# Feed-forward weights mixed a block at a time: TensorE mixes one block of W1, VectorE three, and the first layer runs block by block over four units

## The chip, the cores and the metric

The kernel runs on the 8 NeuronCores of one Trainium2 chip. Each core has five engines with queues of their own, which meet only through semaphores: TensorE (matrix products, into PSUM), VectorE, ScalarE, GpSimd and SyncE (which here only starts transfers). Two cores share one of four images: both compute the whole attention part of that image, and each computes half of its tokens in the feed-forward part.

The metric is the device time of the slowest core in microseconds (us). Times inside an execution are counted from the first instruction of the core's span.

## The reference, cut to what matters

An image of 224x224 is cut into 56x56 patches, which with a class token make 3137 tokens of 128 numbers. After an attention block (a gated delta rule, computed in chunks of 128 tokens) comes a feed-forward layer whose weights depend on the image: a gate of eight numbers `g`, a mean over all tokens, mixes eight "task vectors" into the weights. All of it is in 32-bit floats.

```python
gh = relu(x @ gfc1_w.T + gfc1_b)
g = (gh @ gfc2_w.T + gfc2_b).mean(axis=1)              # 8 numbers an image
W1m = W1 + einsum('be,efd->bfd', g, tv_W1)             # 512 x 128
b1m = b1 + g @ tv_b1
W2m = W2 + einsum('be,edf->bdf', g, tv_W2)             # 128 x 512
b2m = b2 + g @ tv_b2
h = relu(einsum('bsd,bfd->bsf', x, W1m) + b1m)
out = einsum('bsf,bdf->bsd', h, W2m) + b2m
res = x + out
return (res - mean(res)) * rsqrt(var(res) + 1e-5) * lng + lnb
```

Since `g` is a mean over all tokens, no product of the feed-forward part can start before the attention part has gone through its last token.

## The kernel before, in words

Everything is written out by hand: each engine has one function with its instructions in their order, and semaphores (`wait_ge`, `then_inc`) tie the engines together. No scheduler changes that order. The attention part fills the first 185 us or so. The change concerns what comes behind it, and what comes behind it starts when VectorE writes the gate values `g_all` and `g_T` (lines 1506 and 1507).

**Mixing the weights.** `W1` is held transposed in `w1T` as four blocks (`FB` = 4) of 128 columns, and the task vectors in `tv1` in the same way. VectorE mixes the blocks 0 and 1 (`HALF_FB` = 2) as one piece of 256 columns, in a chain of eight multiply-and-add instructions, one for each task vector, each waiting for the one before through `mix_step` (line 1513). It then mixes all of `W2` in the same manner, eight steps of 512 columns. TensorE mixes the blocks 2 and 3: ScalarE scales the identity by each gate value (`ident_g`, line 719), and eight products with `tv1` add up in PSUM (line 2119), upon a product that `start_half` has put there earlier, in the last turns of the attention part (line 1719, between idle products of line 1699 that only keep TensorE at work). ScalarE copies the sum into `w1T` (line 723). Between these, GpSimd mixes the bias `b1`, and TensorE and ScalarE make `b2mix`.

**The two layers.** A core's 13 chunks of tokens are taken in eight units (`UNIT_STARTS`): units 0 to 4 have two chunks (256 tokens), units 5 and 6 one, and unit 7 has one of 65 tokens. `hidden(u)` issues four first-layer products, one for each block of `w1T`, into four PSUM banks (line 2131). ScalarE applies bias and relu to each (line 732), and a bank is free again when that is done. `output(u)` adds up the second layer's products over the four blocks (line 2143). On the chip, a product of 32-bit floats shows as two passes, and so do its weight loads. TensorE's order is hidden 0, 1, 2, 3, output 0, 1, hidden 4, output 2, 3, 4, hidden 5, 6, output 5, hidden 7, output 6, 7.

**The end.** Before the first unit VectorE adds `b2mix` to the tokens that it keeps (`biased`, line 1519) and scales the rest of the skip connection (line 1094). For each unit it then adds `out` and tokens (`res`, line 1554), takes mean and variance (lines 1560 and 1566), adds epsilon (line 1569), and for the unit before it subtracts the mean (`centre`, line 1528) and scales (`finish`, line 1540), while GpSimd computes the inverse root (line 942). SyncE writes each finished unit out.

The functions that the change touches, with the line numbers of the profile:

## Time and profile before

| | |
|---|---|
| median of 3 runs | 220.83 us (220.16 to 220.84) |
| the profiled execution | 221.43 us |
| its slowest core, 5: first to last instruction | 219.7 us |
| the other cores | 216.9 to 218.8 us |
| TensorE busy | 207.9 us, 95% |
| VectorE busy | 179.9 us, 82% |
| ScalarE busy | 136.3 us, 62% |
| GpSimd busy | 94.0 us, 43% |

The busy shares are means over the whole span, and most of it is the attention part, which the change leaves alone but for one product. For the change the last 34 us count, and there the instructions in order of time are to be read, engine by engine. In such a row stand the start, the duration of the group from its first start to its last end, the engine, line and operation, what it writes and reads, and how many instructions are in the group; in brackets, how long the engine had been idle and what ended that. Durations of neighbours overlap a little, as an engine starts an instruction before the one ahead has quite ended. The start of the next group is therefore the better measure of how long one takes.

### The profile page before, as it was taken

To read this page: it belongs to the slowest core of one execution; us is meant where nothing else is said; L and a number is where in the kernel's file an instruction comes from. 1 tells how busy PE (TensorE), PEld (TensorE's weight loads), DVE (VectorE), ACT (ScalarE), POOL (GpSimd) and SP (SyncE) were. 2 spreads that over 40 slices of the span, in tenths; PEclk is the share of its full clock that TensorE was granted. 3 is DMA by queue.
4 is the path that set the end of the run, shared out by engine and by line. 5 is a ranking of instruction groups with operands and counts; after the bars stand their busy time and mean duration, and the time that the engine had idled before them with its cause. 6 is when DMAs were issued, how large, how long until landed. Compare 5 with 4: busy or idle time off the path is not lost.

```text
span 219.7 us, 9551 instructions; the slowest of 8 cores (216.9 to 219.7 us)
## 1 busy us (share of the span) xinstructions
PE 207.9 (95%) x3339; PEld 181.7 (83%) x3339; DVE 179.9 (82%) x842; ACT 136.3 (62%) x579; POOL 94.0 (43%) x255
## 2 busy tenths in 40 slices
PE   7989898999999999999999999999999998999990
PEld 6477586989998989999898989898877886889990
DVE  6466778787989899898989898999997746997795
ACT  2026674858587877768687877877667534593050
POOL 2633445453555627354555637362733521201232
PEclk9999999999999999999999999999999889999998
DMA  4566997000000000000000000000000000000111
GB/s 97 97 144 177 279 292 75 4 3 3 4 1 6 0 4 3 4 6 3 3 6 3 0 4 3 4 4 4 3 4 4 0 0 3 0 0 1 51 48 54
DMA packets 13900, 7.72 MB, mean 35 GB/s; under 512 B 5442, under 2 KB 12471, under 8 KB 13854
## 3 DMA queue, kind: packets, MB, share of 16 engines
q1 hardware_dynamic: 13600, 6.75, 12.7%
q8 instruction: 27, 0.44, 0.9%
q10 hardware_dynamic: 254, 0.37, 0.8%
q14 instruction: 19, 0.16, 0.3%
HBM read 6.30 MB, written 0.82 MB: 32 GB/s over the span
## 4 chain that ended last, share of the span: by engine, by line
PE 76%; issue 9%; POOL 5%; DVE 3%; DMA 2%; SPq 1%; ACT 1%; POOLq 0%; DVEq 0%; ACTq 0%
PE bank L1645 5%; PE bank L1622 4%; PE bank L1692 4%; PE bank L1693 4%; PE bank L2131 3%; PE bank L1658 3%; PE bank L1678 3%; PE bank L1672 3%; PE bank L1666 3%; PE bank L1853 3%; PE bank L1977 3%; PE bank L1741 3%; PE bank L1627 3%; PE bank L1684 3%; PE bank L1749 2%
## 5 line engine op out<-in xcount | busy, mean ns | idle before, releaser
L768 POOL TENSOR_TENSOR oscale<-ovar,half_neg 128x2 f32<-128x2 f32 (+1 forms) x13 | 9.0, 691 | 32.1 <-DVE ovar L1058 32.0
L1622 PE MATMUL bank<-Yd,Bm 32*32 32x32 f32 x800 | 16.7, 194 | 0.6 <-DVE Yd L1318 0.6
L1645 PE MATMUL bank<-Xd,newblk 32*32 32x32 f32 x800 | 16.5, 195 | 0.6 <-DVE newblk L1041 0.6
L1692 PE MATMUL bank<-SA,xs 128*128 128x256 f32 x50 | 15.8, 400 | 0.0
L1693 PE MATMUL bank<-SB,xs 128*128 128x256 f32 x50 | 15.8, 399 | 0.0
L497 ACT COPY xs<-xs 51x259 f32<-51x259 f32 (+1 forms) x13 | 5.2, 398 | 17.1 <-DVE xs L1207 17.1
L1645 PEld LDWEIGHTS bank<-Xd,newblk 32*32 32x32 f32 x800 | 11.1, 106 | 5.2 <-DVE newblk L1041 1.4
L942 POOL TENSOR_TENSOR frs<-fve,half_neg 128x2 f32<-128x2 f32 (+2 forms) x8 | 5.2, 648 | 23.6 <-DVE fve L1569 23.6
L1080 DVE SCALAR_TENSOR_TENSOR state<-state,gsl,bank 128x128 f32<-128x128 f32 x25 | 8.5, 340 | 8.3 <-PE bank L1678 8.1
L1622 PEld LDWEIGHTS bank<-Yd,Bm 32*32 32x32 f32 x800 | 11.5, 105 | 4.5 <-DVE Yd L1318 1.0
L820 POOL TENSOR_TENSOR expo<-euler,logit 128x4 f32<-128x4 f32 x13 | 13.2, 1017 | 4.1 <-ACT logit L524 4.1
L864 POOL COPY Y<-Yd 32x64 f32<-32x64 f32 (+1 forms) x26 | 5.9, 228 | 20.5 <-DVE Yd L1052 20.0
L1052 DVE STREAM_TRANSPOSE Yd<-Xd 128x64 f32<-128x64 f32 (+1 forms) x52 | 12.6, 243 | 1.8
L1041 DVE TENSOR_TENSOR newblk<-bank,masks 128x64 f32<-128x64 f32 (+1 forms) x52 | 11.1, 213 | 2.2 <-PE bank L1622 1.5
L878 POOL COPY X<-Xd 32x64 f32<-32x64 f32 (+1 forms) x52 | 11.8, 227 | 2.4
L2131 PE MATMUL bank<-kept,w1T 128*128 x64 | 12.2, 342 | 0.0
L732 ACT ACTIVATE hid<-bank,b1mix 128x256 f32<-128x256 f32 (+1 forms) x16 | 6.3, 447 | 8.9 <-PE bank L2131 8.9
L2131 PEld LDWEIGHTS bank<-kept,w1T 128*128 128x128 f32 x64 | 10.4, 190 | 1.3 <-issue 0.3
L1693 PEld LDWEIGHTS bank<-SB,xs 128*128 128x128 f32 x50 | 10.1, 202 | 1.5
L1050 DVE TENSOR_TENSOR Xd<-bank,Xd 128x64 f32<-128x64 f32 (+1 forms) x52 | 11.1, 213 | 0.2
L559 ACT ACTIVATE vt<-kvg,vshift,knorm 128x128 f32<-128x128 f32 x25 | 10.8, 478 | 0.0
L469 ACT COPY ogT<-bank 128x256 f32<-128x256 f32 (+1 forms) x13 | 4.7, 364 | 9.6 <-PE bank L1735 9.6
(222 smaller groups left out, 744.7 us busy)
## 6 DMA issues: line engine op xcount, KB each, us to landing
tv<-in_L_ffn_tv_W_dram SPq DMA_DIRECT2D x16, 256.0 KB
out_dram<-y SPq DMA_DIRECT2D x5, 128.0 KB, 1.8
xt<-in_x_dram SPq DMA_DIRECT2D x1, 331.5 KB
rhs_all<-in_projections_dram ACTq DMA_DIRECT2D x1, 257.0 KB
w1nat<-in_L_ffn_W_dram SPq DMA_DIRECT2D x1, 256.0 KB
w2nat<-in_L_ffn_W_dram SPq DMA_DIRECT2D x1, 256.0 KB
xt<-in_x_dram SPq DMA_DIRECT2D x1, 204.0 KB
cwA<-in_taps_dram SPq DMA_DIRECT2D x2, 96.0 KB
```

The lines of the kernel that those rows point to most:

```text
L559: ins = nc.scalar.activation(vt[jj % 2][:, b, :], kvg[jj % 5][:, b, D:2 * D], ACT.Identity, bias=vshift[:, b:b + 1], scale=knorm[jj % 3][: ...
L768: nc.gpsimd.tensor_tensor(oscale[:, 0:n], ovar[:, 0:n], half_neg[:, 0:n], ALU.pow).then_inc(oscale_ready, 1)
L820: nc.gpsimd.tensor_tensor(expo[:, :], euler[:, :], logit[:, :], ALU.pow).then_inc(expo_ready, 1)
L878: ins = nc.gpsimd.tensor_copy(X[jj % 2][sub(r), 0:n, sub(r)], Xd[jj % 3][sub(r), 0:n, :])
L1041: nc.vector.tensor_tensor(newblk[k][:, 0:n, :], split(blk, n, SUB), masks32[:, MASKED.index(k), :].unsqueeze(1).broadcast_to([D, n, SUB]), ...
L1050: nc.vector.tensor_tensor(Xd[s % 3][:, 0:n, :], split(level_ps(k)[1], n, SUB), Xd[s % 3][:, 0:n, :], ALU.add).then_inc(X_of, 1)
L1052: nc.vector.transpose(flat(Yd[s % 3][:, 0:n, :]), flat(Xd[s % 3][:, 0:n, :])).then_inc(Y_of, 1)
L1622: ins = mm(blk[sub(r), b], Bm[s % 3][sub(r), b, sub(r)], Yd[s % 3][sub(r), b, :], start=True, stop=True)
L1645: ins = mm(xps[sub(r), b], newblk[k][sub(r), b, :], Xd[s % 3][sub(r), b, :], start=True, stop=True)
L1692: mm(t, xs[f % 2][:, now:now + C], SA[:, 0:256], start=True, stop=False)
L1693: return mm(t, xs[f % 2][:, before:before + C], SB[:, 0:256], start=False, stop=True)
L2131: mm(hid_bank(k)[:, 0:n * w], w1T[:, k, :], flat(hnT_kept[:, bass.ds(first[0] + UNIT_STARTS[u], n), 0:w]), start=True, stop=True).then_inc ...
```

## The change

TensorE mixes only block 3 (`PE_BLOCK`), VectorE the blocks 0, 1 and 2: first 0 and 1 in turn, task vector by task vector, so that two chains of 128-column steps interleave, then block 2 in a chain by itself, then `W2` as before. The first layer is no longer issued unit by unit: `pieces` lists (unit, block) pairs, block 3 for the units 0 to 3, then block 0 for these four, block 1, block 2, and after that the units 4 to 7 with their four blocks each. ScalarE's relus follow the same list, and piece p uses bank p modulo 4. All pieces of units 0 to 6 are issued ahead of output(0); unit 7's stand between output(4) and output(5). So that all the hidden values can be kept at once, each unit has a home of its own in tiles that the attention part has left (`kvg`, `kT`, `qT`, `kd`), and ScalarE's waits for `out_ps` are gone. The work of the end on VectorE is unchanged.

```diff
-HALF_FB = FB // 2
+WIDE_UNITS = 4
+PE_BLOCK = FB - 1
...
-        hid_tiles = [sbs(FB, "hid", [D, 2 * UNIT * C]), [t[:, :, :].rearrange("p b c -> p (b c)")[:, 0:2 * UNIT * C] for t in kvg[0:FB]]]
-        hid = [[t[:, half * UNIT * C:(half + 1) * UNIT * C] for t in tiles] for tiles in hid_tiles for half in range(2)]
+        hid_own = sbs(FB, "hid", [D, 2 * UNIT * C])
+        hid_homes = [(hid_own, 0), (hid_own, 1), (kvg, 0), (kvg, 1), (kvg, 2), (kT, 0), (qT, 0), (kd, 0)]
...
-        def hid_bank(k):
-            return bank[(0, 1, 4, 5)[k]]
+        pieces = [(u, k) for k in (PE_BLOCK, 0, 1, 2) for u in range(WIDE_UNITS)] + [(u, k) for u in range(WIDE_UNITS, UNITS) for k in range(FB)]
+        def piece(u, k):
+            return pieces.index((u, k))
+        def hid_bank(p):
+            return bank[(0, 1, 4, 5)[p % 4]]
...
-            nc.scalar.copy(w1T[:, HALF_FB:FB, :], split(bank[2][:, HALF_FB * D:FB * D], HALF_FB, D)).then_inc(w1_kept, 1)
+            nc.scalar.copy(w1T[:, PE_BLOCK, :], bank[2][:, at(PE_BLOCK)]).then_inc(w1_kept, 1)
...
-                    if k == 0:
-                        need(act, out_ps, u - 3)
...
-            for k, (t, tv, start, blocks) in enumerate([(w1T, tv1, w1nat, slice(0, HALF_FB)), (w2T, tv2, w2nat, slice(0, FB))]):
-                for e in range(NE):
+            for e in range(NE):
+                for k in (0, 1):
                     if e > 0:
-                        dve.wait_ge(mix_step, NE * k + e)
...
+                        dve.wait_ge(mix_step, 2 * (e - 1) + k + 1)
+                    mixed(w1T, tv1, w1nat, slice(k, k + 1), e).then_inc(mix_step, 1)
+            for e in range(NE):
+                if e > 0:
+                    dve.wait_ge(mix_step, 2 * NE + e)
+                mixed(w1T, tv1, w1nat, slice(2, 3), e).then_inc(mix_step, 1)
+            for e in range(NE):
+                if e > 0:
+                    dve.wait_ge(mix_step, 3 * NE + e)
+                mixed(w2T, tv2, w2nat, slice(0, FB), e).then_inc(mix_step, 1)
...
-                mm(half1, ident[:, :], flat(w1nat[:, HALF_FB:FB, :]), start=True, stop=False)
+                mm(pe_block, ident[:, :], w1nat[:, PE_BLOCK, :], start=True, stop=False)
...
-                ins = mm(half1, ident_g[:, e, :], flat(tv1[:, e, HALF_FB:FB, :]), start=False, stop=(e == NE - 1))
+                ins = mm(pe_block, ident_g[:, e, :], tv1[:, e, PE_BLOCK, :], start=False, stop=(e == NE - 1))
...
+            def hidden(p):
+                u, k = pieces[p]
+                if u == 0 and k in (0, 1):
+                    pe.wait_ge(mix_step, 2 * NE - 1 + k)
+                if (u, k) == (0, PE_BLOCK):
+                    pe.wait_ge(w1_kept, 1)
+                if (u, k) == (0, 2):
+                    pe.wait_ge(mix_step, 3 * NE)
+                need(pe, hid_ready, p - 3)
...
-            for u in (0, 1, 2, 3):
-                hidden(u)
+            for p in range(piece(6, FB - 1) + 1):
+                hidden(p)
             output(0)
             output(1)
-            hidden(4)
             output(2)
             output(3)
             output(4)
-            hidden(5)
-            hidden(6)
+            for k in range(FB):
+                hidden(piece(7, k))
             output(5)
-            hidden(7)
             output(6)
             output(7)
```

Here is VectorE's queue before, from the gate values to the end of the mixing; in a row stand the line, the operation, what it writes and reads, its shape and its waits.

```order
L1513 SCALAR_TENSOR_TENSOR w1T<-tv1,g_all,w1nat 128x256 [waits g_ready]
L1513 SCALAR_TENSOR_TENSOR w1T<-tv1,g_all,w1T 128x256 [waits mix_step] x7
L1513 SCALAR_TENSOR_TENSOR w2T<-tv2,g_all,w2nat 128x512
L1513 SCALAR_TENSOR_TENSOR w2T<-tv2,g_all,w2T 128x512 [waits mix_step] x7
L1519 ISA [waits b2_ready]
L1519 TENSOR_TENSOR kept<-kept,b2mix 128x512
```

VectorE's queue after the change, at the same place (the mixing is now line 1515, `biased` line 1535):

```order
L1515 SCALAR_TENSOR_TENSOR w1T<-tv1,g_all,w1nat 128x128 [waits g_ready]
L1515 SCALAR_TENSOR_TENSOR w1T<-tv1,g_all,w1nat 128x128
L1515 SCALAR_TENSOR_TENSOR w1T<-tv1,g_all,w1T 128x128 [waits mix_step] x14
...
L1515 SCALAR_TENSOR_TENSOR w1T<-tv1,g_all,w1T 128x128 [waits mix_step] x7
L1515 SCALAR_TENSOR_TENSOR w2T<-tv2,g_all,w2nat 128x512
L1515 SCALAR_TENSOR_TENSOR w2T<-tv2,g_all,w2T 128x512 [waits mix_step] x7
L1535 ISA [waits b2_ready]
L1535 TENSOR_TENSOR kept<-kept,b2mix 128x512
```

The eight 256-column steps have become sixteen of 128 (the rows with `x14` and the two ahead of it), and eight more of 128 stand between them and `W2` (their first, which reads `w1nat`, is left out here as it reads like the second row); `W2`'s steps and all that follows keep their order.

TensorE's queue before, from the mixing products to the second unit's pieces (`L2131` is the first layer, `ISA` the instruction that sets a unit's address):

```order
L2119 MATMUL bank2<-tv1,ident_g 128x256 [waits ident_g_ready] x8
L2131 ISA [waits mix_step,ln_ready]
L2131 MATMUL bank0<-kept,w1T 128x256
L2131 MATMUL bank1<-kept,w1T 128x256
L2131 MATMUL bank4<-kept,w1T 128x256 [waits w1_kept]
L2131 MATMUL bank5<-kept,w1T 128x256
L2131 ISA [waits hid_ready]
```

TensorE's queue after the change, from the mixing products to the first piece of block 0 (the first layer is now `L2149`):

```order
L2135 MATMUL bank2<-tv1,ident_g 128x128 [waits ident_g_ready] x8
L2149 ISA [waits w1_kept,ln_ready]
L2149 MATMUL bank0<-kept,w1T 128x256
L2149 ISA
L2149 MATMUL bank1<-kept,w1T 128x256
...
L2149 MATMUL bank4<-kept,w1T 128x256
...
L2149 MATMUL bank5<-kept,w1T 128x256
L2149 MATMUL bank0<-kept,w1T 128x256 [waits hid_ready,mix_step]
```

The mixing products are half as wide, and the first piece waits for ScalarE's copy of block 3 (`w1_kept`) where it waited for VectorE's blocks 0 and 1 (`mix_step`); each of the first four pieces now has an `ISA` of its own ahead of it, since each belongs to another unit, and VectorE's block 0 is wanted at the fifth piece.

## Rows read from the trace of the kernel before

**Rows 1.** The chain of waits in order of time: start, us, what

```profile
190.89 7.05 PE bank L2131 x32
197.94 1.80 PE bank L2143 x16
```

**Rows 2.** Instructions in order of time, TensorE, from the mixing on

```profile
187.27 3.62 PE L2119 MATMUL bank<-tv,ident_g 128*128 128x256 f32 x16
190.77 7.17 PE L2131 MATMUL bank<-kept,w1T 128*128 x32
197.77 3.73 PE L2143 MATMUL bank<-w2T,hid 128*128 128x128 f32 x32
201.34 1.89 PE L2131 MATMUL bank<-kept,w1T 128*128 x8
...
203.07 3.73 PE L2143 MATMUL bank<-w2T,kvg 128*128 128x128 f32 x32
...
208.43 2.10 PE L2131 MATMUL bank<-kept,w1T 128*128 x16
...
210.37 1.06 PE L2143 MATMUL bank<-w2T,hid 128*128 128x128 f32 x8
```

**Rows 3.** Instructions in order of time, VectorE, the mixing and what follows

```profile
186.29 0.57 DVE L1513 SCALAR_TENSOR_TENSOR w1T<-tv,g_all,w1nat 128x256 f32<-128x256 f32 x1
186.89 3.61 DVE L1513 SCALAR_TENSOR_TENSOR w1T<-tv,g_all,w1T 128x256 f32<-128x256 f32 x7
190.42 0.75 DVE L1513 SCALAR_TENSOR_TENSOR w2T<-tv,g_all,w2nat 128x512 f32<-128x512 f32 x1
191.20 5.48 DVE L1513 SCALAR_TENSOR_TENSOR w2T<-tv,g_all,w2T 128x512 f32<-128x512 f32 x7
196.59 1.96 DVE L1519 TENSOR_TENSOR kept<-kept,b2mix 128x512 f32 x2
198.46 0.55 DVE L1094 TENSOR_TENSOR kept<-kept,lng_lnb 128x384 f32 x1
```

**Rows 4.** Instructions in order of time, ScalarE

```profile
186.29 2.45 ACT L719 ACTIVATE ident_g<-ident,g_all 128x128 f32<-128x128 f32 x8 [1.13 <-DVE g_T L1507]
188.64 0.24 ACT L721 COPY b2mix<-bank 128x128 f32<-128x128 f32 x1
190.92 0.37 ACT L723 COPY w1T<-bank 128x256 f32<-128x256 f32 x1 [2.04 <-PE bank L2119]
...
194.95 3.50 ACT L732 ACTIVATE kvg<-bank,b1mix 128x256 f32<-128x256 f32 x8
```

**Rows 5.** Instructions in order of time, VectorE, units 0 to 7

```profile
199.86 0.42 DVE L1554 TENSOR_TENSOR res<-bank,kept 128x256 f32<-128x256 f32 x1 [0.84 <-PE bank L2143]
...
201.68 0.42 DVE L1554 TENSOR_TENSOR res<-bank,kept 128x256 f32<-128x256 f32 x1 [0.39 <-PE bank L2143]
...
205.13 0.42 DVE L1554 TENSOR_TENSOR res<-bank,kept 128x256 f32<-128x256 f32 x1 [1.23 <-PE bank L2143]
...
207.39 0.42 DVE L1554 TENSOR_TENSOR res<-bank,kept 128x256 f32<-128x256 f32 x1
207.74 0.60 DVE L1528 SCALAR_TENSOR_TENSOR centred<-res,fmv,lng_lnb 128x128 f32<-128x128 f32 x2
208.26 0.48 DVE L1560 BATCH_NORM_STATS2 fst<-res 128x6 f32<-128x128 f32 x2
...
211.90 0.29 DVE L1554 TENSOR_TENSOR res<-bank,kept 128x128 f32<-128x128 f32 x1
...
217.39 0.35 DVE L1540 SCALAR_TENSOR_TENSOR y<-centred,frs,kept 65x128 f32<-65x128 f32 x1 [0.53 <-POOL frs L942]
```

**Rows 6.** Groups by line and shape: count, then busy us, mean ns of one

```profile
L1528 DVE SCALAR_TENSOR_TENSOR centred<-res,fmv,lng_lnb 128x128 f32<-128x128 f32 x12 | 3.7, 343 | 0.0
L1513 DVE SCALAR_TENSOR_TENSOR w1T<-tv,g_all,w1T 128x256 f32<-128x256 f32 x7 | 3.4, 485 | 0.2
```

**Rows 7.** Instructions in order of time, TensorE, behind the seeding product

```profile
180.02 0.33 PE L1735 MATMUL bank<-ident,og 128*128 128x128 f32 x1 [0.27 <-DVE og L1064]
```

More of the change, by code:

```diff
@@ L722, in _ @@
             act.wait_ge(w1_ps, 1)
-            nc.scalar.copy(w1T[:, HALF_FB:FB, :], split(bank[2][:, HALF_FB * D:FB * D], HALF_FB, D)).then_inc(w1_kept, 1)
+            nc.scalar.copy(w1T[:, PE_BLOCK, :], bank[2][:, at(PE_BLOCK)]).then_inc(w1_kept, 1)
             act.wait_ge(b1_ready, 1)
-            for u in range(UNITS):
+            for p, (u, k) in enumerate(pieces):
                 w = len(unit_slots(u)) * C if u < UNITS - 1 else LAST
-                for k in range(FB):
-                    act.wait_ge(hid_ps, FB * u + k + 1)
-                    if k == 0:
-                        need(act, out_ps, u - 3)
-                    nc.scalar.activation(hid[u % 4][k][:, 0:w], hid_bank(k)[:, 0:w], ACT.Relu, bias=b1mix[:, k:k + 1]).then_inc(hid_ready, 1)
+                act.wait_ge(hid_ps, p + 1)
+                nc.scalar.activation(hid[u][k][:, 0:w], hid_bank(p)[:, 0:w], ACT.Relu, bias=b1mix[:, k:k + 1]).then_inc(hid_ready, 1)
         @block.gpsimd
@@ L1693, in keys_values @@
                 return mm(t, xs[f % 2][:, before:before + C], SB[:, 0:256], start=False, stop=True)
-            half1 = bank[2][:, HALF_FB * D:FB * D]
+            pe_block = bank[2][:, at(PE_BLOCK)]
             def idle_products(t, count):
@@ L2118, in _ @@
                 pe.wait_ge(ident_g_ready, e + 1)
[L2119 removed]
+                ins = mm(pe_block, ident_g[:, e, :], tv1[:, e, PE_BLOCK, :], start=False, stop=(e == NE - 1))
             ins.then_inc(w1_ps, 1)
             pe.wait_ge(ln_ready, 1)
[L2123 removed]
+            def hidden(p):
+                u, k = pieces[p]
                 n, w = len(unit_slots(u)), C if u < UNITS - 1 else LAST
[L2125 to L2131 removed]
+                if u == 0 and k in (0, 1):
[5 more added lines that the diff above has]
+                need(pe, hid_ready, p - 3)
+                mm(hid_bank(p)[:, 0:n * w], w1T[:, k, :], flat(hnT_kept[:, bass.ds(first[0] + UNIT_STARTS[u], n), 0:w]), start=True, stop=True).then_inc(hid_ps, 1)
             def output(u):
@@ L2135, in output @@
                 if u == 0:
[L2136 removed]
+                    pe.wait_ge(mix_step, 4 * NE)
                 need(pe, res_ready, u - 1)
@@ L2140, in output @@
                 for k in range(FB):
-                    pe.wait_ge(hid_ready, FB * u + k + 1)
+                    pe.wait_ge(hid_ready, piece(u, k) + 1)
                     for t in range(n):
-                        ins = mm(bank[(2, 7)[u % 2]][0:w, at(t)], hid[u % 4][k][:, t * C:t * C + w], w2T[:, k, :], start=(k == 0 and t == 0),
+                        ins = mm(bank[(2, 7)[u % 2]][0:w, at(t)], hid[u][k][:, t * C:t * C + w], w2T[:, k, :], start=(k == 0 and t == 0),
                                  stop=(k == FB - 1), skip_group_check=True)
                 ins.then_inc(out_ps, 1)
-            for u in (0, 1, 2, 3):
-                hidden(u)
+            for p in range(piece(6, FB - 1) + 1):
+                hidden(p)
             output(0)
             output(1)
-            hidden(4)
             output(2)
```

20 lines of the change are left out of this document (7 added, 13 removed).

## The prediction

> **What bounds the kernel now.** I read the chain of waits first, then the instructions in order of time of TensorE, VectorE and ScalarE from 186 us on, then the durations by shape. Everything the change touches begins when the gate values are there, at 186.29 us [rows 3], and the last result is written at 217.39 [rows 5]. The chain goes through TensorE: 32 passes of the first layer and 16 of output(0) stand on it one behind the other, and then VectorE's first residual [rows 1]. From 187.27 to 203.07 TensorE starts each group as the one before it ends: mixing 3.50 us, 16 pieces of the first layer 7.00, output(0) and output(1) 3.57, unit 4's four pieces 1.73 [rows 2]. VectorE is ahead of it in this stretch: W2 is mixed at 196.68 (191.20 + 5.48), while output(0) starts only at 197.77 [rows 2, 3]. So VectorE waits three times for TensorE's products, 0.84, 0.39 and 1.23 us, 2.46 together, before the residuals of units 0, 1 and 2. From unit 2 on (205.13) it waits for no product any more: unit 3 follows after 2.26 us (207.39) and unit 5 after 4.51 more (211.90), with no idle time named ahead of either [rows 5]. The end is therefore the start of unit 2's residual plus a fixed run of VectorE. The question is when res(2) starts.
>
> **TensorE's part of the change.** It keeps one block instead of two. Eight mixing products of 128 columns replace eight of 256. Output products have 128 columns and cost 0.223 each: 16 of them (32 passes) from 197.77 to 201.34 [rows 2]. Eight are 1.79 us, so from 187.27 the mixing issues until 189.06. It can't be fed faster than ScalarE scales the identities, which end at 188.74 (186.29 + 2.45), 0.1 us before the eighth product would start at 188.84 [rows 4]; so this does not bind. ScalarE then copies one block: it started 0.15 us after the mixing's end before (190.77 to 190.92), a 128x128 copy took 0.24 (b2mix), and for the way back to TensorE I add 0.05, an estimate: a third of that 0.15 [rows 2, 4]. The first piece then starts at 189.50 instead of 190.77, 1.27 us earlier. It now waits for ScalarE's copy, and every other piece is queued behind it; that pause of 0.45 is in the sum.
>
> What follows is longer. All pieces of units 0 to 6 now stand ahead of output(0): 7.00 for units 0 to 3, 1.73 for unit 4, and 1.94 for the eight narrow pieces of units 5 and 6 (208.43 to 210.37) [rows 2]. That is 10.67, so output(0) could start at 200.17, 2.40 us later than now. A new address for each of the first four pieces adds three register instructions; such instructions already stand ahead of units 1 to 3, where 16 pieces still take 7.00, so I price them at nothing; the cover is the piece in flight (0.44 us). ScalarE's 24 relus move with their pieces. Eight wide ones took 3.50, 0.44 each, at TensorE's own pace, and a bank comes round only every fourth piece, so they hold nothing up [rows 4]. SyncE's and GpSimd's instructions stay where they are.
>
> The seeding product of the block (line 1719) is half as wide as well, worth some 0.22 us by the output products' price. Idle products follow it, and behind them TensorE sits 0.27 us until VectorE's gated output is there, at 180.02; so this gives nothing, and 0.22 if that wait were not real [rows 7].
>
> **VectorE's part.** Two blocks as one 256-column chain become two interleaved chains of 128 columns, and a third chain is new. The 256-column steps took 0.485 each, and the seven of them with W2's start behind took 3.53 (186.89 to 190.42); with an undelayed last step of 0.485 - 0.08 that leaves 0.52 for a step that waits for the one before, 0.04 over its duration [rows 3, 6]. A 128-column instruction of this kind takes 0.343. Two that don't need each other start 0.26 apart: the pair of 0.60 at 207.74 is 0.26 + 0.34, and the next instruction, which carries a satisfied wait, also starts 0.08 before that pair ends, at 208.26 [rows 5, 6]. Interleaved steps wait for the step before last, which by then is done. So the two chains cost 16 x 0.26 = 4.16, and 0.08 more as the first step ran longer (0.57 against 0.485): 190.53, about where W2 started before.
>
> Block 2 is a chain by itself: 7 x (0.343 + 0.04) + 0.26 = 2.94, until 193.47. TensorE wants it after twelve pieces, at 189.50 + 12 x 0.4375 = 194.75, so that wait is covered by 1.2 us; blocks 0 and 1, ready by 190.55, are wanted at 191.25 and 193.00. W2 takes 6.17 as before (190.42 to 196.59), now until 199.64, and its last step is done at 199.73. Output(0) at 200.17 doesn't wait for it, but the cover has fallen from 1.09 us to 0.44. The bias and the shift take 2.42 (196.59 to 198.46 + 0.55) and end at 202.06 [rows 3].
>
> **The sum.** The first residual starts 2.09 us behind output(0)'s start (197.77 to 199.86): 202.26, just after VectorE is free. The second starts 3.91 behind it (201.68): 204.08; VectorE alone would have been ready at about 203.7 (before, it was ready for the second at 201.68 - 0.39 = 201.29, 1.43 after the first). For the third, TensorE needs 1.79 more, 205.87, and VectorE 2.26 from the second: 206.34. Now VectorE is last. Against 205.13 that is +1.21 us: of the 2.46 us of waiting some 0.55 stays (0.20 and 0.35), so 1.9 are taken away and about 3.1 of added VectorE work put in (2.94, and 0.11 for the interleaving). What follows is unchanged, so the profiled execution's 221.43 (span 219.7 and 1.7 around it) becomes 222.64. The median of the three runs shown is 220.83, 0.60 below the profiled one; with the same +1.21 it becomes 222.04, and I predict 222.0.
>
> **Bounds.** The trace shows no chain of two interleaved mixing steps. By streaming alone, (0.75 - 0.485)/256 a column [rows 3, 6], a 128-column step would be 0.13; serial it would be 0.38. I take 0.26, from the pair of the same shape. With 0.13 the time hardly moves, because TensorE is last up to the second residual. The narrow pieces could run at the 0.223 of output products instead of 0.2425, 0.15 us less. So the low end of the sum is about +1.05. The high end is the first rival's +2.8.
>
> Two steps of 0.343 start 0.26 apart in the rows [rows 5, 6]. The Trainium skill (VectorE: DVE Perf Modes, "The DRAIN you can't avoid") says that after each VectorE operation the pipe is flushed before the next one starts, unless that next one is not held; and under "Rules for kernel authors" it advises to keep the number of chained operations down rather than the semaphores. If these steps are held, by that rule the two chains cost 16 x 0.38 instead of 16 x 0.26. The pairs in the trace speak against it, but they are not this pair of chains.
>
> **Rivals.** First, interleaved steps don't overlap. Then 16 x 0.383 + 0.08 = 6.21 puts block 1's end at 192.50, block 2's at 195.44 and W2's last step at 201.70. TensorE waits 0.8 us before block 2 and then for W2; output(0) at 201.75 gives the second residual at 205.66, the third at 207.92, +2.8: 224.2 on the profiled execution, 223.6 on the median. For it: these steps carry waits, and dependent ones do run 0.04 apart. Against it: the pairs.
>
> Second, the tail is TensorE's and not VectorE's. Then the pieces of units 5 and 6, gone from between output(4) and output(5), shorten the end by their 1.94: 1.21 - 1.94 = -0.73, 220.1 on the median, faster. It would decide from unit 5's residual on. For it: TensorE is at work there too, at 208.43 and 210.37 [rows 2]. Against it: VectorE's residuals from unit 3 on have no idle time for a product ahead of them [rows 5].
>
> Third, both sides of the stage are cheaper than their rows: pieces that keep one block of weights four times in a row run at 0.41, and interleaved steps at 0.20, nearer to streaming. The 20 wide pieces then save 0.55 and the narrow ones 0.15, output(0) starts at 199.47, W2 is done at 198.77, and unit 2 comes 0.70 earlier than forecast: +0.5, 221.3 on the median, no change that can be told. One alone doesn't do it: with the steps at 0.26, W2 holds output(0) at 199.78, +0.8. Against it: 256 columns in 0.4375 are already twice the 0.223 of 128, so streaming seems to set this rate [rows 2].
>
> **How the numbers follow.** Forecast 0.71 (its own range 221.6 to 222.7: +1.05 to +1.6, and 0.3 for the runs' spread of 0.7); first rival 0.14; second 0.06; third 0.09. In 0.02 of the forecast's share the runs' spread hides the loss. A measurement of this kernel can't tell a change of under 0.3%, 0.66 us. So faster 0.06, no change 0.11, slower 0.83. The range 221.2 to 223.5 leaves out the second rival and about half of the first, some 0.13 in all.
>
> **What would show it.** Right: first piece near 189.5, W2's last step near 199.7, output(0) near 200.2 with hardly a wait ahead, residuals near 202.3, 204.1 and 206.3, and the 2.26 spacing kept. Wrong: 128-column steps 0.38 apart (first rival), units 5 to 7 closer together than before (second), 16 first pieces in under 6.6 us (third). If output(0) waits clearly for W2, VectorE's steps are what I mis-sized.

## The result, and the profile after

The changed kernel took 223.42 us (median of four runs, 221.92 to 224.19), the kernel before 220.84 in the same rounds (220.16 to 221.58). The ratio is 1.010, 95% interval 1.0054 to 1.0145: slower, by 1.2 to 3.2 us. The forecast was 222.0, +1.2, with a range of 221.2 to 223.5; the direction is right, the time lies inside the range and near its upper end, and the interval just reaches down to the forecast. Medians here and below are over all executions of a run; ratios and their intervals leave out executions in the slower state, in which one die is over 1% behind at a lower clock or the time is over 1.5% above the kernel's fastest.

The profiled execution took 222.85 us (before 221.43); its slowest core is core 4 with a span of 221.1. To compare cores and kernels I count from T0, the start of VectorE's first mixing step, and call "stage" the time from T0 to the start of the last y. In the profile before, the stage is 31.10 us on all eight cores; after, 32.67 on all eight: **+1.57 us**. T0 itself, averaged over the cores, is 184.71 before and 184.58 after, so what stands ahead of the mixing is not slower.

The first row is the page's busy time. Then come VectorE, TensorE and ScalarE of core 4 in order of time, in the columns of the rows before (T0 is 186.18 here, 186.29 there).

```profile
PE 205.1 (93%) x3339; PEld 179.2 (81%) x3339; DVE 183.2 (83%) x858; ACT 136.2 (62%) x579; POOL 93.5 (42%) x255
...
186.18 0.73 DVE L1515 SCALAR_TENSOR_TENSOR w1T<-tv,g_all,w1nat 128x128 f32<-128x128 f32 x2
186.83 3.80 DVE L1515 SCALAR_TENSOR_TENSOR w1T<-tv,g_all,w1T 128x128 f32<-128x128 f32 x14
190.56 0.33 DVE L1515 SCALAR_TENSOR_TENSOR w1T<-tv,g_all,w1nat 128x128 f32<-128x128 f32 x1
...
193.52 0.75 DVE L1515 SCALAR_TENSOR_TENSOR w2T<-tv,g_all,w2nat 128x512 f32<-128x512 f32 x1
194.31 5.48 DVE L1515 SCALAR_TENSOR_TENSOR w2T<-tv,g_all,w2T 128x512 f32<-128x512 f32 x7
199.70 1.96 DVE L1535 TENSOR_TENSOR kept<-kept,b2mix 128x512 f32 x2
201.57 0.55 DVE L1099 TENSOR_TENSOR kept<-kept,lng_lnb 128x384 f32 x1
202.64 0.42 DVE L1570 TENSOR_TENSOR res<-bank,kept 128x256 f32<-128x256 f32 x1 [0.52 <-PE bank L2161]
...
204.46 0.42 DVE L1570 TENSOR_TENSOR res<-bank,kept 128x256 f32<-128x256 f32 x1 [0.39 <-PE bank L2161]
...
206.59 0.42 DVE L1570 TENSOR_TENSOR res<-bank,kept 128x256 f32<-128x256 f32 x1
...
208.85 0.42 DVE L1570 TENSOR_TENSOR res<-bank,kept 128x256 f32<-128x256 f32 x1
...
187.16 2.01 PE L2135 MATMUL bank<-tv,ident_g 128*128 128x128 f32 x16
189.74 10.98 PE L2149 MATMUL bank<-kept,w1T 128*128 x56 [0.57 <-ACT w1T L731]
200.55 3.74 PE L2161 MATMUL bank<-w2T,hid 128*128 128x128 f32 x32
...
189.20 0.27 ACT L731 COPY w1T<-bank 128x128 f32<-128x128 f32 x1 [0.43 <-PE bank L2135]
```

Read against [rows 2, 3, 5]: TensorE works less in all and VectorE more. VectorE reaches W2 at T0+7.34 (193.52) where it reached it at T0+4.13: 3.21 us of work were put in. Its three waits of 0.84, 0.39 and 1.23 have become 0.52, 0.39 and none: 1.55 are gone. The step from unit 1's residual to unit 2's takes 2.13 where 2.22 were work before (3.45 less the wait of 1.23). 3.21 - 1.55 - 0.09 = 1.57, the whole of the stage's loss. From unit 2 on the spacing is 2.26 again (206.59 to 208.85) with no wait, so the loss reaches the end undiminished. Output(0) starts with no wait for W2 named.

The interval holds both this 1.57 and the 2.58 between the medians, so the difference of the two isn't established. It is the subject of the second group of experiments.

### The profile page after: what moved, and what is told of

Its sections match the earlier page's. It is cut to its first block, busy times and chain, and to the rows that moved or that the text cites. A ratio compares the mean times of both kernels' runs of the same rounds, so it can differ in the third digit from the quotient of the medians.

```text
span 221.1 us, 9566 instructions; the slowest of 8 cores (218.3 to 221.1 us)
## 1 busy us (share of the span) xinstructions
PE 205.1 (93%) x3339; PEld 179.2 (81%) x3339; DVE 183.2 (83%) x858; ACT 136.2 (62%) x579; POOL 93.5 (42%) x255
## 4 chain that ended last, share of the span: by engine, by line
PE 76%; issue 9%; POOL 5%; DVE 3%; DMA 2%; SPq 1%; ACT 1%; POOLq 0%; DVEq 0%; ACTq 0%
PE bank L1661 5%; PE bank L2149 5%; PE bank L1638 4%; PE bank L1708 4%; PE bank L1709 4%; PE bank L1694 3%; PE bank L1674 3%; PE bank L1688 3%; PE bank L1682 3%; PE bank L1869 3%; PE bank L1757 3%; PE bank L1643 3%; PE bank L1700 3%; PE bank L1993 2%; PE bank L1765 2%
## 5 line engine op out<-in xcount | busy, mean ns | idle before, releaser
L2149 PE MATMUL bank<-kept,w1T 128*128 x64 | 12.0, 344 | 0.6 <-ACT w1T L731 0.6
L2149 PEld LDWEIGHTS bank<-kept,w1T 128*128 128x128 f32 x64 | 10.6, 190 | 1.9 <-issue 0.8
L636 ACT ACTIVATE relu_h<-bank,gfc_bc 128x128 f32<-128x128 f32 (+1 forms) x25 | 8.9, 363 | 2.7 <-PE bank L1993 2.7
L497 ACT ACTIVATE cdecay<-decay,cneg 128x128 f32<-128x128 f32 x25 | 8.7, 394 | 2.9 <-issue 2.5
```

Of the source, the lines that this page charges most:

```text
L2149: mm(hid_bank(p)[:, 0:n * w], w1T[:, k, :], flat(hnT_kept[:, bass.ds(first[0] + UNIT_STARTS[u], n), 0:w]), start=True, stop=True).then_inc ...
```

## Experiments on the split and its order

**The changed kernel again,** nothing edited.

> The changed kernel once more, against the kernel before. In the profiled executions the stage from VectorE's first mixing step to its last result takes 31.10 us before and 32.67 after, +1.57, while the medians of four runs lie 2.58 apart. Theory (the loss is all in this stage, the rest is the spread of the attention part from run to run): the medians close up to +1.3 to +1.9 us, and the stage takes 32.6 to 32.7 on every core. Rival (the change also slows what stands ahead of the stage, by about 1.0 us): the medians stay +2.3 to +2.9 apart, and the mean start of the first mixing step over the cores, 184.7 before, is 185.5 or later.

224.34 us (six runs), ratio 1.011 (1.0059 to 1.0164). The stage is 32.66 to 32.68 on cores 2 to 7, as in the first profile, and 34.2 and 34.4 on cores 0 and 1, of which below. A ratio of 1.011 is some 2.5 us, so the gap did not close to the expected 1.3 to 1.9. Nor does what stands ahead take longer: T0, averaged over the cores, is 184.76, where the rival wanted 185.5 or later.

**Interleaving undone:** three chains of 128 columns one behind the other.

```
-            for e in range(NE):
-                for k in (0, 1):
+            for k in (0, 1, 2):
+                for e in range(NE):
...
-                        dve.wait_ge(mix_step, 2 * (e - 1) + k + 1)
+                        dve.wait_ge(mix_step, NE * k + e)
```

> The changed kernel with blocks 0, 1 and 2 mixed one after the other, each a chain of eight 128-column steps. Theory: 24 steps 0.374 apart take 8.98 us instead of 7.34, W2 is done 1.6 later, at 15.2 us from the first step, and TensorE, ready at about 14.6, now waits for it; the stage takes 33.4 to 33.7, +0.8 to +1.0. The chain of waits runs through VectorE's mixing. Rival (steps with waits never overlap, interleaved or not): the steps keep their 0.26 to 0.27 spacing or the stage stays at 32.7.

224.79 us, ratio 1.012 (1.0088 to 1.0155); the stage is 33.72 and 33.73 on the two cores with full clock. VectorE of core 6:

```profile
189.35 0.43 DVE L1515 SCALAR_TENSOR_TENSOR w1T<-tv,g_all,w1nat 128x128 f32<-128x128 f32 x1
...
192.41 0.35 DVE L1515 SCALAR_TENSOR_TENSOR w1T<-tv,g_all,w1nat 128x128 f32<-128x128 f32 x1
...
195.39 0.35 DVE L1515 SCALAR_TENSOR_TENSOR w1T<-tv,g_all,w1nat 128x128 f32<-128x128 f32 x1
...
198.36 0.75 DVE L1515 SCALAR_TENSOR_TENSOR w2T<-tv,g_all,w2nat 128x512 f32<-128x512 f32 x1
```

A chain of eight dependent steps takes 2.98, 0.37 each on average; the sixteen interleaved ones took 4.38 (186.18 to 190.56), 0.27 each. So the first rival describes this kernel, not the change: interleaving does overlap. W2 now starts at T0+9.01, 1.67 later. VectorE's waits ahead of the first two residuals, 0.52 and 0.39 in the change, are none and 0.26 here: they take up 0.65, which leaves 1.02, and the stage loses 1.06. That is what a path of VectorE should do.

**Blocks 0 and 1 as one chain of 256 columns,** as in the kernel before.

```
-                for k in (0, 1):
-                    if e > 0:
-                        dve.wait_ge(mix_step, 2 * (e - 1) + k + 1)
-                    mixed(w1T, tv1, w1nat, slice(k, k + 1), e).then_inc(mix_step, 1)
+                if e > 0:
+                    dve.wait_ge(mix_step, 2 * e)
+                mixed(w1T, tv1, w1nat, slice(0, 2), e).then_inc(mix_step, 2)
```

> The changed kernel with the blocks 0 and 1 mixed as one chain of eight 256-column steps, as before the change, then block 2 and W2. Theory: the 16 interleaved steps took 4.38 us and eight wide ones take 4.13, so W2 is done 0.25 us earlier, which TensorE doesn't wait for; the stage stays at 32.6 to 32.7. Rival (having block 0 earlier matters to TensorE): TensorE waits ahead of block 0's first piece and the stage gets longer by 0.2 us or more.

223.47 us, ratio 1.0065 (1.0024 to 1.0107); stage 32.60 on six cores. The first wide step and the first of block 2 on VectorE, core 2:

```profile
183.13 0.50 DVE L1515 SCALAR_TENSOR_TENSOR w1T<-tv,g_all,w1nat 128x256 f32<-128x256 f32 x1
...
187.69 0.34 DVE L1515 SCALAR_TENSOR_TENSOR w1T<-tv,g_all,w1nat 128x128 f32<-128x128 f32 x1
```

The eight wide steps take 4.56 here, against 4.13 in the kernel before and 4.38 for the sixteen interleaved ones. So W2 starts 0.19 later than in the change, not 0.25 earlier as expected. The steps are no longer than before (0.48 to 0.51), but they start some 0.59 apart instead of 0.52: in this run an instruction of its own that waits for the semaphore stands ahead of each. What brings it there is not shown; each step here adds 2 to `mix_step` where it added 1. Nor are the 0.07 that the stage is shorter a gain. They are in T0, which comes 0.38 behind the gate values here (the start of their instruction) and 0.31 to 0.32 in the change; from the gate values to the last y both take 32.97 to 32.99. So interleaving neither costs nor saves time at the end, as TensorE is last up to the second residual. Of the 3.21 us more on VectorE, block 2's chain is 2.96 (190.56 to 193.52 in the change).

**Units 5 and 6 moved back behind output(4).**

```
-            for p in range(piece(6, FB - 1) + 1):
+            for p in range(piece(4, FB - 1) + 1):
...
-            for k in range(FB):
-                hidden(piece(7, k))
+            for p in range(piece(5, 0), piece(7, FB - 1) + 1):
+                hidden(p)
```

> The changed kernel, but the pieces of units 5 and 6 stand behind output(4) again, as before the change. Theory (TensorE is last up to the second residual because 24 pieces stand ahead of output(0), and VectorE's W2 is close behind): TensorE could start output(0) 12.3 us after the first mixing step, but W2 is done only at 13.6, so output(0) starts at 13.7 instead of 14.4, and the stage takes 31.9 to 32.1 instead of 32.67: 0.6 to 0.7 us gained, no more, with VectorE's mixing now the bound. Rival (TensorE alone is the bound): output(0) at 12.4 and 1.9 us gained. Rival (the tail needs these pieces early): no gain, and waits for products ahead of the residuals of units 5 and 6.

225.01 us, ratio 1.014 (1.0083 to 1.0203). In the profile two cores fell to a lower clock and take 34.7; on the other six the stage is 32.44. VectorE's residuals of units 0 to 2 and 4 to 5, core 0 (T0 185.44):

```profile
201.41 0.42 DVE L1570 TENSOR_TENSOR res<-bank,kept 128x256 f32<-128x256 f32 x1
...
203.10 0.42 DVE L1570 TENSOR_TENSOR res<-bank,kept 128x256 f32<-128x256 f32 x1 [0.26 <-PE bank L2161]
...
205.23 0.42 DVE L1570 TENSOR_TENSOR res<-bank,kept 128x256 f32<-128x256 f32 x1
...
209.76 0.42 DVE L1570 TENSOR_TENSOR res<-bank,kept 128x256 f32<-128x256 f32 x1
...
212.40 0.29 DVE L1570 TENSOR_TENSOR res<-bank,kept 128x128 f32<-128x128 f32 x1 [0.42 <-PE bank L2161]
```

Unit 2 starts at T0+19.79, 0.6 earlier than in the change, as expected. At unit 5 VectorE then waits 0.42 for its product: the eight narrow pieces now stand directly ahead of output(5). So two thirds of the gain are given back, and the stage misses the expected 31.9 to 32.1. A tail of TensorE's, as the second rival had it, appears at this one place and with this size; the changed kernel and the kernel before have no wait there. Unit 0 now starts at once behind the shift (no wait at 201.41), and unit 1 waits 0.26. So of the change's 1.57, some 0.6 come from the narrow pieces that it puts ahead of output(0). At unit 2 0.95 stays against the kernel before (T0+18.84), and it is VectorE's but for the wait of 0.26.

**The same, with units 5, 6 and 7 each one output ahead of their own.**

```
+            output(3)
+            unit(5)
+            output(4)
+            unit(6)
+            output(5)
+            unit(7)
```

> The changed kernel with only units 0 to 4 ahead of output(0), and the pieces of units 5, 6 and 7 each one output ahead of their own. If VectorE's three mixed blocks are the cost that stays, whatever TensorE's order, unit 0's residual starts at T0+15.9 and from unit 1 on every residual follows when VectorE is free, 2.13 to 2.26 us apart: stage 32.0 to 32.1, still 0.9 to 1.0 over the kernel before. If the loss is a matter of the pieces' order, the stage comes to 31.5 or less. A core whose clock falls takes up to 2 us more.

223.03 us, ratio 1.0094 (1.0066 to 1.0122). All eight cores of the profile have a clock of 0.81 from about T0+9 on and a stage of 33.71, so the expected 32.0 to 32.1 was not seen and this run doesn't decide.

**Address instructions ahead of the wait.** Four small products with the same operand stand in for two idle ones, so that the addresses of the first four pieces are set up early.

```
-            idle_products(bank[6], AHEAD[1])
+            idle_products(bank[6], AHEAD[1] - 2)
+            for u in range(WIDE_UNITS):
+                mm(split(bank[6], UNIT, 32), ident[:, :], hnT_kept[:, bass.ds(first[0] + UNIT_STARTS[u], UNIT), 0:32], start=True, stop=True)
```

> The changed kernel, where four short idle products ahead of the mixing (in place of two longer ones) read the tokens of units 0 to 3, so that the instructions that set these addresses stand ahead of the wait for ScalarE's copy and not behind it. Theory (0.27 us pass between the copy's end and the first piece, and 0.2 of them are the address instruction): the first piece starts 0.07 us behind the copy, 3.34 to 3.38 us into the stage instead of 3.56, and the stage of an undisturbed core takes 32.4 to 32.5 instead of 32.67. Rival (0.27 is what a semaphore from ScalarE to TensorE costs here): the first piece stays at 3.5 or later.

226.24 us, two runs; all eight cores fall to 0.81, so its time says nothing. Its order of time on core 3 (T0 186.34), TensorE and then ScalarE's copy:

```profile
186.77 1.10 PE L2134 MATMUL bank<-kept,ident 128*128 x8
187.71 2.00 PE L2137 MATMUL bank<-tv,ident_g 128*128 128x128 f32 x16
190.16 2.18 PE L2151 MATMUL bank<-kept,w1T 128*128 x9 [0.45 <-ACT w1T L731]
...
189.75 0.27 ACT L731 COPY w1T<-bank 128x128 f32<-128x128 f32 x1 [0.82 <-PE bank L2137]
```

From the copy's end (190.02) to the first piece are 0.14 us, against 0.27 in the change (189.47 to 189.74). So about half of that gap goes away when the address instructions no longer stand behind the wait. The stand-ins take 1.10 where the idle products took 0.71, and with them the mixing starts 0.39 later: the first piece comes at T0+3.82, not at the expected 3.34 to 3.38.

**Block 2 given to GpSimd,** with the variants of the runs here for the rest: one chain for blocks 0 and 1, addresses early as above, TensorE's pauses filled as in a run below, and the pieces of units 4 to 7 spread between the outputs.

```
+            terms = tv1[:, :, 2, :]
+            nc.gpsimd.tensor_tensor(terms, terms, g_all[:, :].unsqueeze(2).broadcast_to([D, NE, D]), ALU.mult).then_inc(pool_mix, 1)
+            for i, half in enumerate((4, 2, 1)):
+                pool.wait_ge(pool_mix, i + 1)
+                nc.gpsimd.tensor_tensor(terms[:, 0:half, :], terms[:, 0:half, :], terms[:, half:2 * half, :], ALU.add).then_inc(pool_mix, 1)
```

> A version meant to be faster than both: TensorE mixes block 3, GpSimd block 2 (one product of 1024 columns and four additions, behind its b1), VectorE blocks 0 and 1 as one chain and W2 as before the change. Four blocks for units 0 to 3, output(0) to (2), one piece of unit 4, output(3), its other three, output(4), then units 5 to 7; addresses ahead and pauses filled as in the two kernels above. Theory (the loss comes from VectorE's third block and from pieces put ahead of output(0)): W2 is done at 10.4 us into the stage as before, output(0) starts at 10.4 to 10.8 instead of 14.4, the third residual at 16.6 to 16.9, and the stage takes 29.0 to 29.5, 1.6 to 2.1 less than before the change. Rival (GpSimd's reads slow VectorE's steps, which share memory with it, or it is too slow itself): VectorE's 256-column steps take over 0.55 while GpSimd works, or TensorE waits for block 2 beyond 8.8 us, and the stage stays above 30.5.

222.66 us, ratio 1.0017 (0.9968 to 1.0065), and a stage of 33.05 on every core instead of 29.0 to 29.5. First VectorE's third to fifth step of the chain behind its start, here, then the group of all seven in the run with one chain, both core 2 (count, busy us, mean ns), and then GpSimd and TensorE here:

```profile
187.65 2.08 DVE L1524 SCALAR_TENSOR_TENSOR w1T<-tv,g_all,w1T 128x256 f32<-128x256 f32 x1
189.83 1.31 DVE L1524 SCALAR_TENSOR_TENSOR w1T<-tv,g_all,w1T 128x256 f32<-128x256 f32 x1
191.25 0.76 DVE L1524 SCALAR_TENSOR_TENSOR w1T<-tv,g_all,w1T 128x256 f32<-128x256 f32 x1
```

```profile
L1515 DVE SCALAR_TENSOR_TENSOR w1T<-tv,g_all,w1T 128x256 f32<-128x256 f32 x7 | 3.4, 488 | 0.7
```

```profile
187.56 1.89 POOL L945 TENSOR_TENSOR tv<-tv,g_all 128x1024 f32<-128x1024 f32 x1
189.53 2.79 POOL L948 TENSOR_TENSOR tv<-tv 128x512 f32<-128x512 f32 x3
192.40 0.52 POOL L950 TENSOR_TENSOR w1T<-tv,w1nat 128x128 f32<-128x128 f32 x1
...
193.25 5.45 PE L2156 MATMUL bank<-kept,w1T 128*128 x24 [1.69 <-DVE w1T L1524]
```

VectorE's seven steps take 875 ns on average instead of 488, but not each: the three beside GpSimd's product of 1024 columns and its first two additions take 2.08, 1.31 and 0.76 us, the other four 0.48 to 0.51. Together that is 2.7 us more, nearly the 2.96 of block 2's chain, and TensorE waits 1.69 for it all. W2's steps, which run after GpSimd is done, are not longer (752 ns in both). The Trainium skill (SBUF — State Buffer, "Who interferes with whom") says that a VectorE instruction with two SBUF inputs contends with a GpSimd instruction that reads SBUF, over a shared pair of ports that it calls an exclusive lock. The three long steps agree; the step of 192.11, beside GpSimd's last addition, took 0.49 all the same. Both runs have the waiting instruction ahead of each step.

The longer stage has a second cause: VectorE waits 0.55 and 0.64 for products ahead of the units 4 and 6, where the spread pieces stand. And the time doesn't follow the stage here: 1.95 us more are 0.9%, outside the interval, and the spans, averaged over cores and executions, are 1.21 longer (219.94 against 218.73). How often the clock falls, of which below, differs between the two.

## Experiments on TensorE's clock

Each line of the next views is a stretch of time: start and end, its length, then busy us (and instructions) of TensorE, its weight loads, VectorE, ScalarE and GpSimd, the granted clock as a share of the full one, and the DMA's share and rate. They are cores 0 and 4 of the changed kernel's second profile, which have the same T0 (183.36); under each stand TensorE's pieces and its first output.

```profile
188.00:192.00 4.00, 4.00 (x21) 3.51 (x20) 3.72 (x10) 4.00 (x11) 0.00 (x0) 1.00 0.00 0
192.00:196.00 4.00, 4.00 (x17) 3.43 (x16) 3.82 (x6) 3.69 (x9) 0.00 (x0) 0.84 0.00 0
196.00:206.00 10.00, 10.00 (x74) 9.90 (x74) 7.36 (x24) 3.11 (x10) 1.21 (x2) 0.81 0.01 2
...
186.92 11.85 PE L2149 MATMUL bank<-kept,w1T 128*128 x56 [0.57 <-ACT w1T L731]
198.59 1.64 PE L2161 MATMUL bank<-w2T,hid 128*128 128x128 f32 x11
```

```profile
192.00:196.00 4.00, 4.00 (x22) 3.56 (x21) 3.82 (x6) 4.00 (x11) 0.00 (x0) 1.00 0.00 0
196.00:206.00 10.00, 10.00 (x89) 9.85 (x88) 8.87 (x31) 2.41 (x9) 1.41 (x2) 1.00 0.05 15
...
186.92 10.98 PE L2149 MATMUL bank<-kept,w1T 128*128 x56 [0.57 <-ACT w1T L731]
197.74 2.51 PE L2161 MATMUL bank<-w2T,hid 128*128 128x128 f32 x21
```

The first piece starts at the same moment. Then core 0's clock goes to 0.81 of the full 2.4 GHz, while its TensorE has been busy without a break since 186.92; core 4 stays at 1.00. Output(0) comes 0.85 later, and the stage ends 1.55 later on core 0 and 1.74 on core 1. As the time of a run is that of its slowest core, a fall on any one of the eight can set it. The Trainium skill (TensorE: Matmul & The Clock Gate, "Seeing it yourself") tells of a limiter that takes a whole die to 13/16 of 2.4 GHz, 0.8125. The level agrees with the 0.81 here; the cores don't always, since here two cores of a die fell and two did not.

**Pauses filled.** TensorE pauses longer than before in two places: behind the half-wide seeding product (0.27 grew to 0.48) and, newly, ahead of the first piece (0.57). Here idle products bring the first back to 0.26 and fill the second.

```
-                keep_busy(stages, STEPS - 2, 4)
+                keep_busy(stages, STEPS - 2, 5)
...
+            idle_products(bank[6], 2)
```

> The changed kernel with TensorE's new pauses filled: two more idle products while it waits for ScalarE's copy of block 3 (0.45 of a 0.57 us pause), and one more behind the seeding product, which became half as wide. Of the profiled cores so far, the changed kernel shows 14 with a stage of 32.67 us at a granted clock of 1.00, and two of 34.2 and 34.4 on which the clock falls to 0.81 about 9 us into the stage. Theory (those falls come from the pauses that the change has put into TensorE's stream): no core falls to 0.81 inside the stage, all eight take 32.6 to 32.8, and the median comes to +1.4 to +1.9 us over the kernel before. Rival (the falls are the chip's and come whatever the kernel does): one to four of eight cores show 34 us or more again, and the median stays at +2.2 us or more.

223.39 us (12 runs), ratio 1.0038 (1.0011 to 1.0066). Cores 0 to 3 have a stage of 32.67, cores 4 to 7 one of 33.3. Core 4:

```profile
191.00:196.00 5.00, 5.00 (x26) 4.43 (x25) 4.79 (x7) 5.00 (x13) 0.00 (x0) 1.00 0.00 0
196.00:201.00 5.00, 5.00 (x39) 4.97 (x38) 3.86 (x7) 2.58 (x9) 0.00 (x0) 0.82 0.01 3
201.00:206.00 5.00, 5.00 (x47) 5.00 (x46) 4.41 (x21) 0.00 (x0) 1.40 (x2) 1.00 0.08 26
```

The falls are still there, though shorter, and the clock comes back to 1.00 while TensorE is busy all the time: so the pauses alone don't make them. The time is 0.85 us over the kernel before, less than the theory's 1.4 to 1.9 and the rival's 2.2. Whether filling the pauses helped the time is not shown, as the unfilled change was not timed on that chip.

**A pause put into the kernel before:** no idle products behind the seeding product.

```
-                keep_busy(stages, STEPS - 2, 4)
+                keep_busy(stages, STEPS - 2, 0)
```

> The kernel before the change, with the four idle products behind its seeding product left out, so that TensorE pauses some 0.9 us longer there and everything else is as it was. Theory (pauses of TensorE shortly ahead of the stage make its clock fall in the stage): on one core or more the granted clock falls to about 0.81 in the stage, which then takes 32.3 us or more instead of 31.10. Rival (the new order of pieces or the new tiles bring the falls): all eight cores keep 31.1 at a clock of 1.00.

223.33 us, one run. All eight cores fall from about T0+12 on, four of them for some 15 us (stage 33.1 to 33.2) and four for some 5 (31.7 to 31.8). Core 0:

```profile
191.00:196.00 5.00, 5.00 (x24) 4.39 (x24) 4.82 (x7) 5.00 (x13) 0.00 (x0) 1.00 0.00 0
196.00:201.00 5.00, 5.00 (x37) 4.92 (x36) 3.23 (x9) 1.33 (x4) 0.51 (x1) 0.86 0.01 2
201.00:206.00 5.00, 5.00 (x32) 4.68 (x32) 2.86 (x13) 1.90 (x4) 0.90 (x2) 0.81 0.10 30
```

So the old split falls too. One run can't show that the pause is the reason, and the kernel before in another order, shown below, falls on two cores without it.

**The kernel before, unchanged,** on the chip of the run with units 5 to 7 each one output ahead and of the next section's two.

> The kernel before, unchanged, profiled beside the others on their chip. Two theories on the falls of TensorE's granted clock to 0.81 inside the stage. If they come from what the change does to TensorE (its new pause, its new order), this kernel shows 1.00 on all eight cores from VectorE's first mixing step to the last output, with a stage of 31.10 us on each. If they come from the chip and only need TensorE to be at work, some cores fall here too and their stages take 31.7 to 33.2 us, as in the run of the kernel before without four idle products. Either way the undisturbed stage is 31.10.

221.92 us against 221.61 for the same kernel timed as the kernel before: ratio 0.996 (0.9918 to 1.0008). The stage is 31.09 to 31.10 on all eight cores, with a clock of 1.00 as long as TensorE works in it.

Counted over the profiles, cores whose clock falls to 0.81 inside the stage: the kernel before 0 of 8 twice, in the two new orders shown below 2 and 0, without the idle products 8; the changed kernel 0 and 2; one chain 2, units 5 and 6 moved 2, pauses filled 4, serial 6, units 5 to 7 each one output ahead and the early addresses 8 each; with GpSimd 0, although TensorE pauses 1.69 us there. Over the executions that the ratios use, the share of cores with a mean clock under 0.970 is 7 to 13% for the kernel before (three chips, 67 executions) and 3 and 6% in its new orders, 12% for the changed kernel's first four and 38% for its next six, and 29 to 34% for its relatives with a ratio but the one with GpSimd (1%). So falls are more frequent with this change, except in its first set, and neither a pause nor its absence settles where. Which property of the stream brings them stays open.

## A version that should beat both

The profile after had shown that VectorE's waits, 2.46 us in the kernel before, are what could be had. The 1.23 ahead of unit 2 is one of order: unit 4's four pieces stand ahead of output(2) [rows 2]. In the kernel before I moved them, with no change in the mixing:

```
             output(1)
-            hidden(4)
             output(2)
+            hidden(4, (0, 1))
             output(3)
+            hidden(4, (2, 3))
             output(4)
             hidden(5)
-            hidden(6)
             output(5)
+            hidden(6)
+            output(6)
             hidden(7)
-            output(6)
             output(7)
```

> The kernel before, with unit 4's pieces moved behind output(2), two of them ahead of output(3) and two ahead of output(4), and those of units 5, 6 and 7 each directly ahead of its output or the one before. No mixing is changed. If VectorE's 1.23 us of waiting ahead of unit 2's residual is a wait that order alone makes, output(2) starts at T0+15.05 instead of T0+16.78 (T0 is VectorE's first mixing step), unit 2's residual follows as soon as VectorE is free, at T0+17.65 instead of T0+18.83, unit 4's at T0+22.4 instead of T0+23.36, and the stage takes 30.2 us: 0.9 less, 0.4% of the time. If TensorE's work altogether sets the end, later residuals wait for their products and the stage takes 30.8 to 31.1.

221.66 us against 221.61, ratio 1.002 (0.9986 to 1.0054). Six cores have a stage of 30.34, 0.76 less; cores 2 and 3 fell to 0.81 and took 33.6. VectorE of core 0 (T0 183.29), units 2 to 4:

```profile
200.81 0.42 DVE L1554 TENSOR_TENSOR res<-bank,kept 128x256 f32<-128x256 f32 x1
...
203.19 0.43 DVE L1554 TENSOR_TENSOR res<-bank,kept 128x256 f32<-128x256 f32 x1 [0.17 <-issue]
...
205.84 0.42 DVE L1554 TENSOR_TENSOR res<-bank,kept 128x256 f32<-128x256 f32 x1 [0.43 <-PE bank L2143]
```

Unit 2 starts at T0+17.52, 1.3 earlier; 0.17 and 0.43 of new waiting at units 3 and 4 give part of it back. The time doesn't show the gain: 0.76 us less would be a ratio of 0.9966, below the interval.

**The same, without the two idle products ahead of the mixing** (AHEAD = (4, 0)).

> As the run with the kernel before in another order, and in addition without the two idle products behind the product of b2, so that TensorE starts its mixing products as soon as the first scaled identity is there. If TensorE's mixing is what the first piece waits for, the first piece starts 0.4 us earlier (T0+4.06 instead of T0+4.48), unit 0's residual at T0+13.15, unit 1's at T0+14.97, unit 2's at T0+17.25, and the stage takes 29.8 us. If TensorE then waits for ScalarE's identities or for the copy instead, the gain over the order alone is under 0.2 us. If idle products hold up the clock, some cores fall to 0.81 in the stage where the run with the order alone shows 1.00.

221.32 us against 221.61, ratio 0.998 (0.9948 to 1.0014); stage 30.34 on all eight cores, and the mean span over cores and executions is 217.38 against 218.03. TensorE of core 0 (T0 185.59):

```profile
186.04 3.72 PE L2119 MATMUL bank<-tv,ident_g 128*128 128x256 f32 x16
190.06 4.15 PE L2131 MATMUL bank<-kept,w1T 128*128 x18 [0.30 <-DVE w1T L1513]
```

The mixing starts 0.53 earlier, but the first piece stays at T0+4.47: it now waits 0.30 for VectorE's blocks. In the old split the two engines came to the first piece at the same time, and shortening one side alone gains nothing; so the expected 29.8 was missed. The stage is faster on every undisturbed core; that the kernel's time is, these runs can't tell.

## Why the prediction was right, and where it was off

Times from T0, forecast and measured (core 4):

| step | forecast | measured |
|---|---|---|
| first piece | 3.21 | 3.56 |
| block 2 starts on VectorE | 4.24 | 4.38 |
| W2 starts | 7.18 | 7.34 |
| W2's last step done | 13.44 | 13.61 |
| output(0), no wait for W2 | 13.88 | 14.37 |
| residual of unit 0 | 15.97 | 16.46 |
| unit 1 | 17.79 | 18.28 |
| unit 2, VectorE last | 20.05 | 20.41 |
| end of the stage against before | +1.21 | +1.57 |

- **The mechanism** held: 3.1 us of VectorE work against 1.9 of waiting taken away was the forecast, 3.2 against 1.55 the measurement. That VectorE sets the end from unit 2 on, the 2.26 spacing and output(0) without a wait were seen as forecast.
- **The mis-sized step is "the first piece then starts at 189.50".** It was 0.35 late: the copy started 0.10 later and ran 0.03 longer, and the way back to TensorE took 0.27 where I had put 0.05, an estimate with no row of that kind behind it. The new address instructions I priced at nothing, under the cover of a piece in flight, and the first 16 pieces took 7.01 as forecast. But the one of the first piece itself stands behind that piece's wait, where no piece is in flight, and had no term; the run with early addresses puts it at 0.13.
- **The narrow pieces** took 2.09 instead of 1.94, at ScalarE's pace of 0.26 (the four relus of one unit took 1.04, 199.04 to 200.08). The 24 pieces took 10.81 instead of 10.67. With the first piece's 0.35 this is output(0)'s +0.49; 0.13 came back as unit 2 followed unit 1 after 2.13 instead of 2.26.
- **The interleaved steps:** 0.27 instead of 0.26. The rule of the Trainium skill that the prediction sets against the rows (VectorE: DVE Perf Modes, "The DRAIN you can't avoid") would have given 0.38 for held steps; the dependent chains of the serial run take 0.37 on average. The interleaved steps start before the one ahead of them (0.33 long) has ended, so they are not held.
- **The first rival** (no overlap) is refuted by the interleaved steps' own 0.27, and the serial run shows its price on the stage: 1.06 over the change. **The second** appeared only when units 5 and 6 were moved back, as 0.42 at unit 5. **The third** (both sides cheaper) failed on both sides: 16 pieces took 7.01, and steps start 0.27 apart.
- **A slip in the sum:** of the waits, 0.20 and 0.38 stay by its own numbers (204.08 less 203.7), not 0.20 and 0.35. The forecast doesn't change by it, since it goes by 206.34; measured were 0.52 and 0.39.
- **Left out altogether:** TensorE's granted clock. The sum took every TensorE row at full clock, and nothing in it or in the range stood for a core at 0.81, which lengthened the stage by 1.55 and 1.74 us in the change's second profile and by 0.6 to 3.3 in the other runs where an undisturbed stage is known. That the median lies 1.0 above the stage's +1.57 can be this: in the two slowest of the first four executions (223.99 and 224.19) the slowest core is the one with the lowest mean clock, 0.963. It is not shown, as those two have no trace. And it was partly luck that 223.42 stayed under the range's end of 223.5: the next six executions, on a chip where the kernel before was slower too, have a median of 224.34.

## What to carry to other kernels

When work moves from one engine to another, add it to the engine that sets the end of the last stretch, and set against it only the waits that engine has. Where two engines reach a meeting point together, relieving one gives nothing until the other is relieved. Before a split is changed, ask of each wait whether an order alone removes it: here an edit of a few lines took 0.76 us from the stage, though not measurably from the time, while the new split with its order added 1.57.

## What the runs showed of the hardware

- From ScalarE's copy to the product that waits for it passed 0.27 us with the product's address instructions behind the wait, and 0.14 with the addresses set up before.
- VectorE's 256-column step with two SBUF inputs took 2.08, 1.31 and 0.76 us beside three of GpSimd's instructions, and 0.48 to 0.51 otherwise.
- Steps of 128 columns on VectorE start 0.26 to 0.28 apart in two interleaved chains, from the third step on, and 0.39 apart where each waits for the one before.
- TensorE's granted clock fell to 0.81 in the middle of an unbroken run of products, on two, four, six or all eight cores; where not all fell, the others stayed at 1.00 at the same place of the same program. In the run with the pauses filled it came back to 1.00 after some 5 us, with TensorE busy throughout.
